# Audio tower on eight cores: queries and keys projected once into a compact tile and laid out by SBUF to SBUF transfers

### Which function is being tuned?

```python
def _L1_attn_ref(x, qkv_w, qkv_b, out_w, out_b):
    h, c = 8, d // 8                       # 8 heads of 16 channels
    qkv = (x @ qkv_w.T + qkv_b).reshape(b, s, h, 3, c)
    q, k, v = (qkv[..., 0, :], qkv[..., 1, :], qkv[..., 2, :])
    scores = jnp.einsum('bshc,bthc->bhst', q, k) * factor
    attn = jax.nn.softmax(scores, axis=-1)
    ctx = jnp.einsum('bhst,bthc->bshc', attn, v).reshape(b, s, d)
    return ctx @ out_w.T + out_b
h = h + _L1_attn_ref(_layernorm(h), ...)   # after the first three layers, before the experts
```

### What was edited?

The projection weights shrink from 8 groups of 128 rows to 2 (all keys, all queries, each head once). ScalarE writes the high part of each to a compact tile QK, VectorE the low part; nine transfers per batch, issued from SyncE, copy the rows into the blocks of Q and KZ, three of 190 KB for the queries and six of 95 KB for the keys. Each head's three products now stand in 96 partitions, the upper 32 of KZ hold constants that GpSimd writes once per lane, and the first score pass reads 96 partitions. GpSimd's masking is gone. The split weights are 768 columns narrower. The orders of all engines are written anew, and SyncE gets one.

```diff
-SPLIT = [("k1", 512), ("e1", 512), ("qk", 8 * D), ("w1", E1 * H1)]
+MAX_AT = 96
+SPLIT = [("k1", 512), ("e1", 512), ("qk", 2 * D), ("w1", E1 * H1)]
...
 ORDER (TensorE, first pair)
-        b0.turn1 a1.last b0.qk0 b0.qk0/k b0.qk1 b0.qk1/k b0.qk2 b0.qk2/k b1.turn1 b0.qk3 b0.qk3/k b0.values
-        b1.qk0 b0.s0 b0.s0/1 b0.s1 b1.qk0/k b0.s1/1 b0.s2 b0.s2/1 b0.s3 b0.s3/1 b0.s4 b0.s4/1 b0.s5 b0.s5/1
+        a1.last b0.k b0.q b0.values b1.turn1 b1.k b0.s0 b0.s0/1 b1.q b0.s1 b0.s1/1 b0.s2 b0.s2/1 b0.s3
...
 ORDER (TensorE, second pair)
+        c1.e1 c1.e1/1 c1.e1/2 b3.k b3.q b3.values b2.turn1 c1.q1 c1.p2 c1.e2 b2.k b2.q c1.e2/1 c1.e2/2 c1.q2
+        b2.values b3.s0 b3.s0/1 c1.p3 c1.e3 b3.s1 b3.s1/1 c1.e3/1 b3.s2 b3.s2/1 b3.s3 c1.e3/2 c1.q3 b2.s0
...
+    "sync": """
+        m0.kh m0.qh m0.kl m0.ql m1.kh m1.qh m1.kl m1.ql o0.out m3.kh m3.qh m3.kl m3.ql m2.kh m2.qh m2.kl
+        m2.ql o1.out o2.out o3.out
+    """.split(),
...
+            def sp_m(b):
+                l, n = ab_of(b)
+
+                def queries(block, x):
+                    sp.dma_start(l.Q[block * 2 * HD:(block + 1) * 2 * HD, :, :].bitcast(F32), l.QK[:, x, :].bitcast(F32))\
+                        .then_inc(l.q_moved.sem, 16)
+
+                def keys(block, x):
+                    for i in range(2):
+                        lo = (2 * block + i) * HD
+                        sp.dma_start(l.KZ[lo:lo + HD, i::2, :].bitcast(F32), l.QK[64 * i:64 * i + 64, x, :].bitcast(F32))\
+                            .then_inc(l.k_moved.sem, 16)
+
+                yield "m.kh"
+                if n == 0:
+                    sp.wait_ge(l.presets.sem, l.presets.per)
+                sp.wait_ge(l.qk_hi.sem, l.qk_hi.at(n, 1))
+                keys(0, 0)
+                keys(2, 0)
+
+                yield "m.qh"
+                sp.wait_ge(l.qk_hi.sem, l.qk_hi.through(n))
+                queries(0, 2)
+                queries(1, 2)
+
+                yield "m.kl"
+                sp.wait_ge(l.qk_lo.sem, l.qk_lo.at(n, 1))
+                keys(1, 1)
+
+                yield "m.ql"
+                sp.wait_ge(l.qk_lo.sem, l.qk_lo.through(n))
+                queries(2, 3)
...
 GpSimd, once per lane
+                    yield "b.keys"
+                    g.tensor_copy(l.KZ[:, :, :], C[:, C_AT["picks"][0]:C_AT["picks"][1]].unsqueeze(2)
+                                  .to_broadcast([128, NH, NT])).then_inc(l.presets.sem, 1)
...
-                for p in range(4):
-                    yield f"b.qk{p}/k"
-                    g.wait_ge(l.kc_out.sem, l.kc_out.at(n, p + 1))
-                    gate(4 * b + p)
-                    for i in range(2):
-                        last = g.tensor_scalar(l.KZ[:, 2 * p + i, :], l.QKL[:, (2 * p + 1) % 4, :], col("head", i), 0.0,
-                                               ALU.mult, ALU.add)
-                    last.then_inc(l.k_out.sem, 1)
...
 TensorE
-                    for i in (2 * p, 2 * p + 1):
...
-                        mm3(l.P[:, (1 + i) % 3, 0:NT], ws("qk", i), (l.XHb[:, :], l.XLb[:, :])).then_inc(l.qk_mm.sem, 1)
+                for i, name in enumerate(("b.k", "b.q")):
...
+                    mm3(l.P[:, 1 + i, 0:NT], ws("qk", i), (l.XHb[:, :], l.XLb[:, :])).then_inc(l.qk_mm.sem, 1)
...
                         if u == 0:
-                            pe.wait_ge(l.presets.sem, 1)
-                            pe.wait_ge(l.q_out.sem, l.q_out.through(n))
+                            pe.wait_ge(l.presets.sem, l.presets.per)
+                            pe.wait_ge(l.q_moved.sem, l.q_moved.through(n))
+                            pe.wait_ge(l.k_moved.sem, l.k_moved.through(n))
...
-                        pe.matmul(l.P[0:TP, (1 + u) % 3, 0:NT], chunk(l.Q[:, h // 2, :], c), l.KZ[:, h, :],
+                        pe.matmul(l.P[0:TP, (1 + u) % 3, 0:NT], chunk(l.Q[0:MAX_AT, h // 2, :], c), l.KZ[0:MAX_AT, h, :],
...
 ScalarE
-                for i in range(8):
...
+                for i, name in enumerate(("b.k", "b.q")):
+                    yield name
                     s.wait_ge(l.qk_mm.sem, l.qk_mm.at(n, i + 1))
+                    s.activation(l.QK[:, 2 * i, :], l.P[:, 1 + i, 0:NT], ACT.Identity,
+                                 bias=col("qkb", i)).then_inc(l.qk_hi.sem, 1)
...
 VectorE
+                for i, name in enumerate(("b.k", "b.q")):
+                    yield name
+                    v.wait_ge(l.qk_hi.sem, l.qk_hi.at(n, i + 1))
+                    v.scalar_tensor_tensor(out=l.QK[:, 2 * i + 1, :], in0=l.P[:, 1 + i, 0:NT], scalar=col("qkb", i),
+                                           in1=l.QK[:, 2 * i, :], op0=ALU.add, op1=ALU.subtract).then_inc(l.qk_lo.sem, 1)
...
-                    v.tensor_tensor(l.Q2[:, p, :], l.P[:, 0, 0:NT], l.Q[:, p, :], ALU.add).then_inc(l.q2_out.sem, 1)
+                    v.tensor_copy(l.Q[MAX_AT:128, p, :], l.P[MAX_AT:128, 0, 0:NT]).then_inc(l.q2_out.sem, 1)
```

More of the change, by code:

```diff
@@ L91 @@
     "gpsimd": """
[L92 to L97, removed]
+        b1.presets a0.window a0.root a1.window a1.root a0.rstd1 a1.rstd1 b0.presets b0.keys s0.fc1 s0.qk
+        s0.w1/0 s0.w1/1 s0.w1/2 s0.w1/3 a0.bias b1.keys a0.rstd2 a1.bias a1.rstd2 b0.rstd1 b0.bias b1.rstd1
+        a2.window b0.rstd2 b1.bias a2.root a2.rstd1 a3.window a3.root a3.rstd1 b1.rstd2 a2.bias a2.rstd2
+        a3.bias a3.rstd2 b3.rstd1 b2.rstd1 b3.bias b2.bias b2.rstd2 b3.rstd2
     """.split(),
@@ L101 @@
         a0.hid0/e a0.hid1 a0.hid1/e a0.hid2 a0.hid2/e a0.hid3 a0.hid3/e a0.queries a0.queries/1 a0.queries/2
[L102 to L105, removed]
@@ L111 @@
[L111 to L115, removed]
@@ L116 @@
[L116 to L135, removed]
@@ L141 @@
[L141 to L150, removed]
+        a0.queries/3 a0.keys a1.turn1 a0.keys/1 a0.keys/2 a0.keys/3 a0.emb a0.emb/1 a0.emb/2 a1.hid0
@@ new lines @@
+        a1.hid0/e a1.hid1 a1.hid1/e a0.scores a1.hid2 a1.hid2/e a1.hid3 a1.hid3/e s0.ob a1.queries a0.probsT
+        a0.attend a0.attend/1 a0.attend/2 a1.queries/1 a1.queries/2 a1.queries/3 a1.keys a1.keys/1 a1.keys/2
+        a1.keys/3 a1.emb a1.emb/1 a1.emb/2 a0.turn2 a1.scores a0.attn a1.probsT a0.fc1_0 a1.attend
+        a1.attend/1 a1.attend/2 a0.fc1_1 a0.fc1_2 a0.fc1_3 a0.fc2 a0.fc2/1 a0.fc2/2 a0.fc2/3 a1.turn2
+        a0.last a1.attn a1.fc1_0 a1.fc1_1 a1.fc1_2 a1.fc1_3 a1.fc2 a1.fc2/1 a1.fc2/2 b0.turn1 a1.fc2/3
@@ new lines @@
+        a1.last b0.k b0.q b0.values b1.turn1 b1.k b0.s0 b0.s0/1 b1.q b0.s1 b0.s1/1 b0.s2 b0.s2/1 b0.s3
+        b0.s3/1 b0.s4 b0.s4/1 b0.s5 b0.s5/1 b0.s6 b0.s6/1 b0.s7 b0.s7/1 b1.values b0.s8 b0.s8/1 b0.s9
+        b0.s9/1 b0.s10 b0.s10/1 b0.s11 b1.s0 b1.s0/1 b0.s11/1 b0.maxT b1.s1 b1.s1/1 b0.st0 b1.s2 b1.s2/1
+        b1.s3 b0.st0/1 b0.st0/2 b1.s3/1 b0.st1 b0.st1/1 b1.s4 b1.s4/1 b0.st1/2 b0.st2 b0.st2/1 b1.s5 b1.s5/1
+        b0.st2/2 b1.s6 b1.s6/1 b0.st3 b0.st3/1 b1.s7 b1.s7/1 b0.st3/2 b0.st4 b0.st4/1 b1.s8 b0.st4/2 b1.s8/1
@@ new lines @@
+        b1.s9 b1.s9/1 b0.av0 b0.av0/1 b0.av0/2 b0.st5 b0.st5/1 b1.s10 b1.s10/1 b1.s11 b0.st5/2 b0.st6
+        b0.st6/1 b1.s11/1 b0.st6/2 b0.st7 b1.maxT b0.st7/1 b0.st7/2 b1.st0 b1.st0/1 b0.av1 b0.av1/1 b0.av1/2
+        b1.st0/2 b1.st1 b0.ctx b1.st1/1 b1.st1/2 b1.st2 b1.st2/1 b0.ctxT b1.st2/2 b1.st3 b1.st3/1 b0.proj
+        b1.st3/2 b1.st4 b1.st4/1 b1.st4/2 b1.av0 b1.av0/1 b1.av0/2 b1.st5 b1.st5/1 a2.window b1.st5/2 b1.st6
+        a2.conv b1.st6/1 b1.st6/2 a2.conv/1 c0.turn2 b1.st7 a2.conv/2 b1.st7/1 c0.router b1.st7/2 b1.av1
@@ new lines @@
+        b1.av1/1 b1.av1/2 b1.ctx c0.first a2.turn1 b1.ctxT b1.proj c0.combT a2.hid0 a2.hid0/e a2.hid1
+        a2.hid1/e a2.hid2 a2.hid2/e a2.hid3 a2.hid3/e c0.bias a3.window a3.conv a3.conv/1 a3.conv/2
+        a2.queries a2.queries/1 a2.queries/2 a2.queries/3 a2.keys a2.keys/1 c0.p0 c0.e0 c0.e0/1 c0.e0/2
+        c0.q0 a2.keys/2 a3.turn1 a2.keys/3 a2.emb a3.hid0 a3.hid0/e a3.hid1 a3.hid1/e a3.hid2 a3.hid2/e
+        a3.hid3 a3.hid3/e a2.emb/1 a2.emb/2 a3.queries a2.scores a3.queries/1 a3.queries/2 a3.queries/3
@@ new lines @@
+        a3.keys a3.keys/1 a3.keys/2 a3.keys/3 a3.emb a3.emb/1 a3.emb/2 a2.probsT a3.scores a2.attend
+        a2.attend/1 a2.attend/2 c0.p1 c0.e1 c0.e1/1 c0.e1/2 a3.probsT c0.q1 c0.p2 a3.attend a3.attend/1
+        c0.e2 c0.e2/1 c0.e2/2 c0.q2 a3.attend/2 c0.p3 c0.e3 c0.e3/1 c0.e3/2 c0.q3 a2.turn2 c0.p4 c0.e4
+        c0.e4/1 c0.e4/2 c0.q4 a2.attn c0.p5 c0.e5 c0.e5/1 c0.e5/2 c0.q5 c0.p6 c0.e6 c0.e6/1 c0.e6/2 c0.q6
+        a2.fc1_0 a2.fc1_1 a3.turn2 c0.e7 c0.e7/1 c0.e7/2 a3.attn a2.fc1_2 c1.turn2 a2.fc1_3 c1.router
@@ new lines @@
+        a3.fc1_0 a3.fc1_1 a3.fc1_2 a3.fc1_3 a3.fc2 a3.fc2/1 a3.fc2/2 c1.first a3.fc2/3 a2.fc2 a2.fc2/1
+        c1.combT a3.last a2.fc2/2 a2.fc2/3 c1.bias c1.p0 a2.last c1.e0 c1.e0/1 c1.e0/2 c1.q0 b3.turn1 c1.p1
+        c1.e1 c1.e1/1 c1.e1/2 b3.k b3.q b3.values b2.turn1 c1.q1 c1.p2 c1.e2 b2.k b2.q c1.e2/1 c1.e2/2 c1.q2
+        b2.values b3.s0 b3.s0/1 c1.p3 c1.e3 b3.s1 b3.s1/1 c1.e3/1 b3.s2 b3.s2/1 b3.s3 c1.e3/2 c1.q3 b2.s0
```

(68 more changed lines are left out.)

162 lines of the change are left out of this document (59 added, 103 removed).

### What does the profiler show before the change?

One profiled execution on the slowest core, in us unless ns is written; L12 is line 12 of the kernel. 1 busy time (PEld: TensorE's weight loads), 2 busy tenths in 40 slices (PEclk: granted clock), 3 DMA queues, 4 the chain that ended last, 5 costly groups with the idle time before them and its releaser, 6 DMA issues.

```text
span 338.6 us, 5274 instructions; the slowest of 8 cores (336.4 to 338.6 us)
## 1 busy us (share of the span) xinstructions
PE 303.2 (90%) x1930; PEld 247.1 (73%) x1930; DVE 201.0 (59%) x623; ACT 180.4 (53%) x370; POOL 70.3 (21%) x120
## 2 busy tenths in 40 slices
...
GB/s 139 307 274 32 1 3 0 0 0 2 1 0 1 2 0 2 0 3 0 3 0 0 2 0 16 8 3 0 3 0 0 2 23 2 0 2 0 2 1 44
DMA packets 3473, 7.43 MB, mean 22 GB/s; under 512 B 444, under 2 KB 2552, under 8 KB 3192
## 3 DMA queue, kind: packets, MB, share of 16 engines
...
## 4 chain that ended last, share of the span: by engine, by line
PE 62%; DVE 21%; ACT 11%; issue 3%; POOL 1%; DMA 1%; SPq 0%; DVEq 0%; ACTq 0%
PE PC L1027 7%; DVE MX L1412 7%; PE P L765 6%; ACT ET L1181 5%; PE P L914 4%; PE P L696 4%; PE P L932 4%; PE P L725 4%; PE P L698 4%; PE P L697 4%; PE P L1027 3%; PE P L775 3%; PE P L803 2%; PE PC L696 2%; PE P L895 2%
## 5 line engine op out<-in xcount | busy, mean ns | idle before, releaser
L1412 DVE TENSOR_REDUCE MX<-P 124x1 f32<-124x367 f32 x96 | 44.8, 530 | 5.7 <-PE P L895 5.3
L1181 ACT ACTIVATE ET<-P 124x372 f32<-124x372 f32 (+1 forms) x96 | 40.2, 493 | 5.9 <-PE P L932 4.6
L1212 ACT ACTIVATE G<-PC,C 128x372 f32<-128x372 f32 x48 | 27.1, 571 | 28.8 <-PE PC L698 28.6
L1027 PE MATMUL PC<-W,G 128*124 128x128 f32 x288 | 38.6, 273 | 0.7 <-ACT G L1212 0.7
L1027 PEld LDWEIGHTS PC<-W,G 128*124 128x124 f32 x288 | 36.6, 186 | 1.6 <-ACT G L1212 1.3
L932 PE MATMUL P<-Q,KZ 128*124 128x372 f32 (+1 forms) x96 | 32.1, 389 | 3.0 <-ACT ET L1181 1.6
L895 PE MATMUL P<-KZ,Q 128*124 128x372 f32 x96 | 31.9, 377 | 1.1 <-DVE MX L1412 0.7
L603 POOL TENSOR_TENSOR smA<-smA,EXPO 124x3 f32<-124x3 f32 (+1 forms) x12 | 12.2, 1014 | 90.2 <-DVE smA L1320 58.3
L932 PEld LDWEIGHTS P<-Q,KZ 128*124 128x124 f32 (+1 forms) x96 | 16.4, 183 | 15.5 <-ACT ET L1181 8.0
L1502 DVE SCALAR_TENSOR_TENSOR HC<-PC,CB,HC 124x128 f32<-124x128 f32 x72 | 20.8, 344 | 11.0 <-PE PC L1027 10.6
L1155 ACT ACTIVATE QKL<-P,C 128x372 fp32r<-128x372 f32 x32 | 19.7, 662 | 13.5 <-PE P L698 13.5
...
## 6 DMA issues: line engine op xcount, KB each, us to landing
...
XX<-in_x SPq DMA_DIRECT2D x8, 95.5 KB, 4.3
...
```

What stands on the lines that cost most here:

```text
L1027: mm = pe.matmul(tm((e + 1) % 2, k.PC)[:, c, :], chunk(k.G1[:, (2 * e + j) % 4, :], c), w("w2", 2 * e + j), start=(j == 0), stop=(j == 1))
L1181: s.activation(l.ET[0:rows, h % ET_HEADS, k, :], l.P[0:rows, st_bank(i), 0:NT], ACT.Exp, scale=FACTOR).then_inc(l.exp1.sem, 1)
L1212: s.activation(k.G1[:, t % 4, :], k.PC[:, bank, 0:NT], ACT.Gelu, bias=col("b1", t))\
L1412: v.tensor_reduce(l.MX[:, u // CH, u % CH:u % CH + 1], l.P[0:TP, (1 + u) % 3, 0:L], AX.X, ALU.max)\
```

### How long did it take before?

| what | value |
|---|---|
| time, median of 3 runs | 341.39 us (340.81 to 341.41) |
| the profiled execution's own time | 340.45 us |
| its span in the trace (slowest core) | 338.6 us |
| TensorE busy | 303.2 us, 90% of the span |
| VectorE busy | 201.0 us, 59% |
| ScalarE busy | 180.4 us, 53% |
| GpSimd busy | 70.3 us, 21% |
| chain that ended last, by engine | TensorE 62%, VectorE 21%, ScalarE 11% |
| projections of queries and keys | 81.9 to 103.5 us and 224.9 to 243.5 us |

### What was expected?

It took TensorE and VectorE as nearly full where each pair's attention begins, VectorE alone bounding the first pair's scores. From 341.4 us, 1 us (first pair) and 4.5 us (second) come off: 336.0 us, 331.0 to 341.5 in 8 of 10 cases.

### Faster or slower?

Slower: a run takes 4.7% more time than it did.

The kernel after takes 357.62 us (356.71 to 357.82), the kernel before 341.10 us in the same rounds: ratio 1.0472, 95% interval 1.0445 to 1.0499. The change makes the kernel 16.5 us slower; the prediction was 336.0 us. The profiled execution spans 354.9 us on its slowest core, against 338.6 us before, at a mean granted TensorE clock of 0.92.

The account below looks back on a forecast made before the run.

Parts of the forecast that it names:

- about 7 us: Before each pair's scores: 1.14 MB of transfers per batch at 0.3 take 3.8 us, plus some 3 us of latency.
- the load's rate: Transfer estimate: while loading, the kernel moved up to 307 GB/s; from this, 1.14 MB / 0.3 = 3.8 us.
- the sum: Whole kernel: 341.4 - 1 - 4.5 = about 336 us.
- some 1.6 us of growth: Before the first pair's scores: their start moves from 89.4 us to perhaps 91 us.
- the experts of batch 1 fill TensorE there: Second pair: experts hide the transfers; of 6 us on each of two full engines, 4 to 5 us are gained.
- six splits of 0.51 us: First pair: batch 1's splits between the reductions are given back on VectorE; net gain about 1 us.
- Elsewhere nothing changes: Outside the starts of the attention stages: exponentials and experts set the pace, so no change in time.
- the way to the slow side: Before both pairs: nine transfers from one queue take 14 us, TensorE and VectorE idle; end near 345 us; slower 0.14.
- Its figure of 14 us: Slow side, before both pairs: nine transfers issued one after another from one queue take 14 us, not 7.
- its end near 345 us: Slow side, whole kernel: with TensorE and VectorE idle before both pairs, it ends near 345 us; slower 0.14.

### Why was the prediction wrong?

**The main cause.** Each pair's scores wait for nine SBUF to SBUF transfers, and that wait is longer than was assumed and is not hidden. With the transfers left out, and the query tile filled with constants, the kernel took 343.95 us in place of 357.62 us: 13.7 of the 16.5 us lost. With the same nine transfers at half the bytes it took 349.65 us. In the profiles the larger part lies in the second pair: with the transfers the time to the first scores is 4.1 us longer in the first pair (13.45 against 9.35 us), and the beginning of the second pair takes 10.7 us more (36.45 against 25.73 us).

**The landing was mis-sized.** The prediction gave the nine transfers of a batch, 1.14 MB, about 7 us: the 300 GB/s of the loads plus 3 us. From the first issue to the first score it took 11.5 us in the first pair (83.83 to 95.36 us) and 12.2 us in the second (234.56 to 246.77 us). While TensorE waited, the DMA engines were saturated (share 1.11) and moved 123 GB/s, so the load's rate was the wrong row to borrow. Two more things had no term in the sum. SyncE's nine issues of 0.6 us stand behind each other: with half the bytes it still took 8.3 us, and the last issue began 5.8 us after the first (issuing from a second queue was not tried). And the next batch's first key transfers were issued before the last of this batch had landed: between 83.8 and 95.3 us 1.40 MB moved (120 GB/s for 5.4 us, 123 GB/s for 6.1 us), and 1.14 MB were batch 0's. By the 123 GB/s the difference is an estimate of some 2 us.

From the first projection to the first score the stretch grew from 7.49 to 13.45 us; the forecast was some 1.6 us of growth. Of the 6.0 us, 1.9 us stay without the transfers. There TensorE waited 4.20 and 1.61 us for batch 1's normalisation, where it had six more projections of batch 0 to do before the change.

**The transfers did not hide in the second pair.** The forecast was that the experts of batch 1 fill TensorE there and 4 to 5 us are gained. In fact what the written order put ahead of batch 3's first score ran out: TensorE sat idle 5.88 us before it. More experts of batch 1, from the fourth on, stood behind that score in the order; whether they could have filled the wait was not tried. Batch 2's transfers queued behind batch 3's and landed 7.8 us after them, so VectorE ran short of scores to reduce. From the pair's first projection to batch 2's transposed maxima the time grew from 29.62 to 36.45 us on the slowest core. The gain itself was nearly sized rightly: without the transfers the stretch takes 25.73 us, 3.9 us less than before. With batch 2's query split moved ahead of batch 3's first maximum in VectorE's order, batch 2's first score still came 7.84 us behind batch 3's; with half the bytes it came 6.0 us behind, so the bytes alone do not explain it.

**The removed work hardly shortened the first pair's scores.** Back from VectorE were to come six splits of 0.51 us, 3 us. The stretch of batch 0's scores fell only from 14.54 to 13.97 us. The projections that went had also kept TensorE busy between the scores; without them the granted clock stood at 0.50 (the 1.2 GHz level) from about 89 to 119 us, against 1.00 before. The prediction had no term for it. With extra matmuls that hold the clock in the waits and among the first scores, the score stretch took 12.87 us and the kernel 356.03 us, 1.6 us less, by intervals that overlap. With the transfers left out as well, such matmuls took the kernel from 343.95 to 340.15 us; some 2.3 us of these 3.8 us lie in the stretches from the first projection on, the rest mainly in the scatter of the cores ahead of them.

**"Elsewhere nothing changes" was off too.** From batch 0's transposed maxima to the window sums of batch 2 the time grew by 1.1 us, and from there to the second pair's projections by 1.7 us, and as much in the run without transfers. That points to the new orders; no run undid them alone, so their share is only argued.

**What was right.** The prediction named this mechanism as the way to the slow side: nine transfers from one queue, slower than assumed, with TensorE and VectorE idle in front of both pairs. Its figure of 14 us came closer to the 11.5 and 12.2 us than the 7 us of the sum; its end near 345 us was still 12 us short.

The Trainium skill, "TensorE: Matmul & The Clock Gate", section "Loop structure matters more than you think", describes a long wait for a DMA between matmuls as what takes TensorE to its lower level. The trace agrees in the second pair: in the idle 5.88 us before batch 3's first score the granted clock went from 1.00 (242 to 244 us) to 0.50 (246.7 to 248 us). In the first pair it had fallen by 89.2 us, after idle stretches of 3.28 and 1.61 us in which TensorE waited for VectorE, and before the wait for the transfers began; there it fell in the transfer-free run too.
